# Negated row maxima from three reductions in an attention and expert-layer kernel

## The chip, the cores and the metric

The kernel runs on one core of a Trainium2 chip. The metric is the device time of one execution in microseconds. A core has TensorE (matmuls), VectorE, ScalarE, GpSimd (called POOL in the profile) and SyncE (SP), which here only issues DMA transfers; each engine works through its own list of instructions in order, and semaphores tie the lists together.

## The reference

Input x is 4 sequences of 2048 tokens with 512 features, in float32. The whole computation:

- xn is x normalised over its features (mean 0, variance 1).
- s is causal self-attention of xn: 16 heads of 32 features, rotary position embedding on queries and keys, scores divided by sqrt(32), softmax over the keys up to the query's own, times the values, then a 512 x 512 output matrix.
- g is silu of a mixture of 8 experts of xn: a router picks two experts for each token, each expert computes down(silu(gate(xn)) * up(xn)), and the two results are added with softmax weights.
- The output is x + s * g.

The softmax needs a maximum over each query's scores, so that the exponentials stay in range: exp((score - max) / sqrt(32)). The change is in how the negated maximum is made.

## The kernel before, in words

The program has five stages, one behind the other: `project` (normalisation, queries, keys, values and router logits), `route` (sorting of tokens by expert), `attend` (attention), `experts` and `combine`. The change is in `attend` alone, which lies between about 740 and 3086 us of the profiled execution.

`attend` runs 16 iterations (`NIT`), one for each batch and each group of 4 heads (`QUAD`). The 2048 queries of an iteration are four chunks of 512 (`CH`). Two kinds of score tiles are computed by TensorE:

- Score pieces (`scores`, L1077): 128 queries as partitions by up to 512 keys, into one of three PSUM banks (`s_psum`, `SU = 3`). VectorE reduces each piece to its maximum (L989, into `piece_max`). The bank is free again when that reduction is done (`s_used`), and L1077 waits for that.
- Transposed scores (L1100, with `maskT` on the diagonal by L1098): 128 keys as partitions by up to 512 queries, into `t_psum`. Here the negated maxima come in as two further rows of the contraction: rows 96 and 97 of `qt` hold the high and the low part of the negated maximum, against rows of ones in `kt`. ScalarE then only takes the exponential (L1048, into the ring `probsT` of 16 tiles). TensorE multiplies these by the values (L1110) and sums them over the keys with a matrix of ones (L1129); POOL adds tiles together ahead of that (L937), so that L1129 has fewer to do.

The two parts are needed because the matmul takes its operands in a rounded 32-bit form (float32r): the high part is the negated maximum rounded to it, the low part what the rounding left. When the last piece of a chunk has been reduced, VectorE makes them: L996 reduces the piece maxima to the row maximum, L1002 scales it by -1 into the high part, L1004 computes -max - high into the low part, and L1009 transposes both, each waiting for the one before. SP copies the transposed rows into `qt` (L885, 8 copies for a chunk). The order on each engine is written out by hand in `AttentionPlan`: an iteration has 40 rounds (4, 8, 12 and 16 for the four chunks), each with four transposed tiles "T" and, alternating with them, four score pieces "S" which belong to a round 19 later (`AHEAD`). So the maximum of a chunk is made some 19 rounds before the transposed scores that use it, partly in the iteration before. In the plan the maximum of chunk 2 is made around round 5; in the same rounds VectorE also inverts the sums of the previous iteration's last chunk (L1014, L1018, L1023), and POOL multiplies that chunk's output by them (L943). Iteration 0 has no iteration before it, and so lacks these.

TensorE's instructions run in the order of the plan: a score piece that has to wait for its bank holds up everything behind it, transposed tiles included. `qt` of a chunk is loaded by SP (L766), keys and values by L757 and L760.

Of the kernel before, what the change touches and what calls it, by code (L numbers as in the profile page):

```python
# [20 lines left out]
P = 128  # L21
# [3 lines left out]
TPC = CH // P  # L25
# [3 lines left out]
QUAD = P // DH  # L29
# [14 lines left out]
def build(nc, x, wqkvT, woutT, rwT, rb, wg, wu, wd, cos, sin, cmask, cmaskT, identb, ident, cst, out):  # L44
# [31 lines left out]
    with top:  # L76
        sb, _, _ = scope(top, "kept")
        ident_sb = sb("ident_sb", [P, P], f32)
        logits = sb("logits", [P, NT, E], f32)
        pos = sb("pos", [P, 2, NT], i32)  # L80
        wts = sb("wts", [P, 2, NT], f32)
        padpos = sb("padpos", [P, 2 * E], i32)
        blk_e = sb("blk_e", [1, NBLK], i32)

        project(nc, scope, x, wqkvT, rwT, rb, cos, sin, ident, ident_sb, logits, qk_d, v_d, xn_d)
        with ExitStack() as ctx:
            operands = AttentionOperands(nc, scope, ctx, qk_d, v_d, cmask, cmaskT, identb)
            route(nc, scope, cst, logits, pos, wts, padpos, blk_e, operands)
            attend(nc, scope, operands, xn_d, attn_d, xs_d, pos, padpos)
        experts(nc, scope, wg, wu, wd, xs_d, ys_d, ident_sb, blk_e)  # L90
        combine(nc, scope, x, woutT, attn_d, ys_d, pos, wts, out)
# [698 lines left out]
def reached(engine, sem, value):  # L790

    if not isinstance(value, int) or value > 0:
        engine.wait_ge(sem, value)
# [7 lines left out]
def attend(nc, scope, operands, xn_d, attn_d, xs_d, pos, padpos):  # L801
# [4 lines left out]
    f32, f32r, bf16 = mybir.dt.float32, mybir.dt.float32r, mybir.dt.bfloat16  # L806
    i32 = mybir.dt.int32
    ALU, ACT, AX = mybir.AluOpType, mybir.ActivationFunctionType, mybir.AxisListType.X
# [4 lines left out]
    p = AttentionPlan()  # L813
# [7 lines left out]
    with ExitStack() as ctx:  # L821
        sb, ps, sem = scope(ctx, "attend")
# [5 lines left out]
        zf = sb("z_inverse", [P, 2, CH], f32)  # L828
        ot = sb("attn_out", [P, 2, CH], f32)
        mx = sb("piece_max", [P, 2, QUAD, TPC, CPB], f32)  # L830
        m4 = sb("row_max", [P, 2, QUAD, TPC], f32)
        mneg = sb("neg_max_parts", [P, 2, 2, QUAD, TPC], f32r)
        mrow = sb("neg_max_turned", [P, 2, DH], f32)
        xrow = sb("xn_tile", [P, D], f32)
        place = sb("row_index", [P, 2], i32)
# [12 lines left out]
        m4_done, m_hi, m_lo, m_turned = (sem("row_max_done"), sem("neg_max_high"), sem("neg_max_low"),  # L848
                                         sem("neg_max_turned"))
# [8 lines left out]
        def iterations(engine, run):  # L858

            run(-1, p.part((1,)))  # L860
            run(0, p.part((0, 1)))
            with nc.Fori(1, NIT - 1, engines=bass.OrderedEngineSet([engine.engine]), hint_back_edge=True) as i:
                run(i, p.body)
            run(NIT - 1, p.part((-1, 0)))
            run(NIT, p.part((-1,)))
# [110 lines left out]
        @block.vector  # L976
        def _(dve):
            dve.wait_ge(started, 1)

            def run(it, part):  # L980
                for kind, ahead, n, k in part:
                    own = it + ahead
                    if kind == "S":
                        c, t, piece, hp = p.units[n]
                        h, i = 2 * hp + k, 2 * n + k
                        w = CH if piece < c else (t + 1) * P
                        s = c % 2
                        dve.wait_ge(s_full, own * 2 * NS + i + 1)
                        nc.vector.tensor_reduce(mx[:, s, h, t, piece:piece + 1], s_ps[i % SU][:, 0:w],  # L989
                                                AX, ALU.max).then_inc(s_used, 1)  # L990
                        if (t, piece, h) != (TPC - 1, c, QUAD - 1):
                            continue

                        done = own * CPB + c + 1
                        dve.wait_ge(s_used, own * 2 * NS + i + 1)
                        nc.vector.tensor_reduce(m4[:, s, :, :], mx[:, s, :, :, 0:c + 1], AX, ALU.max)\  # L996
                            .then_inc(m4_done, 1)

                        dve.wait_ge(m4_done, done)
                        top = m4[:, s, :, :]  # L1000
                        high, low = mneg[:, s, 0, :, :], mneg[:, s, 1, :, :]
                        nc.vector.tensor_scalar(high, top, -1.0, None, ALU.mult).then_inc(m_hi, 1)  # L1002
                        dve.wait_ge(m_hi, done)
                        nc.vector.scalar_tensor_tensor(out=low, in0=top, scalar=-1.0, in1=high.bitcast(f32),  # L1004
                                                       op0=ALU.mult, op1=ALU.subtract).then_inc(m_lo, 1)

                        reached(dve, m_in[s], (own * 2 + c // 2) * 128)
                        dve.wait_ge(m_lo, done)
                        nc.vector.transpose(mrow[:, s, :], mneg[:, s, :, :, :].bitcast(f32)  # L1009
                                            .rearrange("p j h t -> p (j h t)")).then_inc(m_turned, 1)  # L1010
                    elif kind == "R":
                        if k == 0:
                            dve.wait_ge(z_done, own * NZ + p.groups.index(("tri", n, TPC * n, TPC)) + 1)
                            nc.vector.transpose(zt[:, :, :].rearrange("p b j -> p (b j)"), z_ps[:, :])\  # L1014
                                .then_inc(z_cp, 1)
                        elif k == 1:
                            dve.wait_ge(z_cp, own * CPB + n + 1)
                            nc.vector.reciprocal(zr[:, :], zt[:, :, 0]).then_inc(inverted, 1)  # L1018
                        else:
                            dve.wait_ge(inverted, own * CPB + n + 1)  # L1020

                            reached(dve, ot_done, own * CPB + n - 1)
                            nc.vector.transpose(zf[:, n % 2, :].rearrange("p (b j) -> p b j", j=DH),  # L1023
                                                zr[:, :].rearrange("p (b o) -> p b o", o=1)
                                                .to_broadcast([P, CH // DH, DH])).then_inc(z_back, 1)

            iterations(dve, run)

        @block.scalar
# [500 lines left out]
```

## Time and profile before

| | |
|---|---|
| time, median of 3 runs | 4686.82 us (4682.15 to 4689.67) |
| the profiled execution: its own time, its span | 4686.36 us, 4684.7 us |
| TensorE busy (matmuls) | 4396.5 us, 94% of the span |
| VectorE busy | 3010.8 us, 64% |
| ScalarE busy | 2385.7 us, 51% |
| POOL busy | 2400.9 us, 51% |
| mean granted TensorE clock, as a share of 2.4 GHz | 0.967 |
| reductions L989 in `attend` | 2560, mean 604 ns |
| POOL sums L937 of 512 columns | 1024, mean 1209 ns |

The span is the time from the first to the last instruction; the execution's own time has a little around it. A busy TensorE is not TensorE at its peak. The granted clock is 1.00 at 2.4 GHz and 0.50 at 1.2 GHz. Idle time of an engine counts only where another one, in the end the last of the chain, waits for it.

### The profile page before, as it was taken

Reading aid. Unit: us, or ns where it says so; the run is one execution under the profiler, and the core shown is the slowest. Engines: PE = TensorE matmul, PEld = TensorE weight load, DVE = VectorE, ACT = ScalarE, POOL = GpSimd, SP = SyncE. Lnnn points to the kernel's source line nnn. Section 1 sums busy time; section 2 is a strip of 40 time slices with the busy share of each in tenths; the row PEclk is TensorE's granted clock in tenths of the full one; section 3 lists DMA queues with packets and bytes.
Section 4 is the critical chain, followed back from the end, with each engine's and each line's share of the span. In section 5 each row is a group of like instructions: output and inputs, shape, how many; then the busy total and the mean of one; then the engine's idle time right before and its main releaser. Section 6 shows DMA issues by size and latency. Waiting matters only on the chain. (4 is left out here: it accounts for less than half of the span.)

```text
span 4684.7 us, 95249 instructions
## 1 busy us (share of the span) xinstructions
PE 4396.5 (94%) x27420; PEld 2916.6 (62%) x27420; DVE 3010.8 (64%) x5276; ACT 2385.7 (51%) x4767; POOL 2400.9 (51%) x2520
## 2 busy tenths in 40 slices
PE   7999977999999999999999999979999999999888
PEld 5777754444444444444444454459999999999633
DVE  4555547767777677776777777636666666666565
ACT  2222222555555555555555555556666666666411
POOL 2333343777777777777777777731111111111353
PEclk9999986999999999999999999989999999999899
DMA  4555555323333133332333323147777777777797
GB/s 178 183 183 183 187 179 111 79 56 98 87 98 85 45 97 92 93 87 54 88 96 89 85 64 81 38 151 234 235 236 235 236 236 235 233 234 235 235 341 272
DMA packets 365131, 710.25 MB, mean 152 GB/s; under 512 B 37456, under 2 KB 70352, under 8 KB 358480
## 3 DMA queue, kind: packets, MB, share of 16 engines
q1 hardware_dynamic: 292544, 529.74, 38.4%
q0 software_dynamic: 26880, 88.10, 5.7%
q10 hardware_dynamic: 45456, 89.14, 5.1%
q8 instruction: 149, 2.44, 0.2%
q14 instruction: 102, 0.84, 0.1%
HBM read 495.05 MB, written 210.76 MB: 151 GB/s over the span
## 5 line engine op out<-in xcount | busy, mean ns | idle before, releaser
L1048 ACT ACTIVATE attend_probsT<-attend_t_psum 128x512 f32<-128x512 f32 (+3 forms) x2560 | 1261.6, 536 | 1088.9 <-PE attend_t_psum L1100 1019.7
L989 DVE TENSOR_REDUCE attend_piece_max<-attend_s_psum 128x1 f32<-128x512 f32 (+3 forms) x2560 | 1430.2, 604 | 560.7 <-PE attend_s_psum L1077 546.4
L937 POOL TENSOR_TENSOR attend_prob_sums<-attend_probsT 128x512 f32<-128x512 f32 (+1 forms) x1024 | 1210.1, 1209 | 542.1 <-ACT attend_probsT L1048 541.1
L1077 PE MATMUL attend_s_psum<-attend_operands_k_rows,attend_operands_q_rows 96*128 96x512 f32 (+3 forms) x2560 | 1043.0, 411 | 97.1 <-DVE attend_piece_max L989 95.8
L1100 PE MATMUL attend_t_psum<-attend_operands_q_rows,attend_operands_k_rows 98*128 98x512 f32 (+3 forms) x2560 | 1059.1, 416 | 3.4 <-ACT attend_probsT L1048 3.3
L1244 POOL TENSOR_TENSOR experts_hidden_part<-experts_hidden,experts_hidden_part 128x256 fp32r<-128x256 f32 x288 | 235.4, 817 | 1075.4 <-ACT experts_hidden_part L1286 1075.4
L1222 DVE TENSOR_TENSOR experts_weights_part<-experts_raw,experts_weights_part 128x512 fp32r<-128x512 f32 x876 | 629.8, 751 | 159.3 <-ACT experts_weights_part L1217 142.2
L1100 PEld LDWEIGHTS attend_t_psum<-attend_operands_q_rows,attend_operands_k_rows 98*128 98x128 f32 x2560 | 501.8, 196 | 311.9 <-ACT attend_probsT L1048 150.3
L1110 PE MATMUL attend_o_psum<-attend_probsT,attend_operands_v_blocks 128*32 128x512 f32 (+3 forms) x5120 | 614.7, 553 | 3.2 <-ACT attend_o_sum L1054 3.0
L1077 PEld LDWEIGHTS attend_s_psum<-attend_operands_k_rows,attend_operands_q_rows 96*128 96x128 f32 x2560 | 514.2, 201 | 150.4 <-DVE attend_piece_max L989 118.7
L1217 ACT ACTIVATE experts_weights_part<-experts_raw 128x512 fp32r<-128x512 f32 x876 | 506.2, 618 | 22.7 <-DMA experts_raw<-in_wg 21.6
L1329 PE MATMUL experts_gate_psum<-experts_xT_part,experts_weights_part 128*128 128x256 f32 x3456 | 467.7, 285 | 1.6 <-DVE experts_xT_part L1233 1.6
L1329 PE MATMUL experts_up_psum<-experts_xT_part,experts_weights_part 128*128 128x256 f32 x3456 | 462.4, 283 | 0.0
L1329 PEld LDWEIGHTS experts_gate_psum<-experts_xT_part,experts_weights_part 128*128 128x128 f32 x3456 | 439.5, 192 | 7.5 <-issue 2.0
L1329 PEld LDWEIGHTS experts_up_psum<-experts_xT_part,experts_weights_part 128*128 128x128 f32 x3456 | 436.2, 192 | 0.0
L1343 PE MATMUL experts_y_psum<-experts_weights_part,experts_hidden_part 128*128 128x512 f32 x1728 | 405.3, 390 | 0.0
L422 PE MATMUL project_qk_half<-project_xT_part,project_w_part 128*128 128x512 f32 x1536 | 375.7, 398 | 0.0
L1343 PEld LDWEIGHTS experts_y_psum<-experts_weights_part,experts_hidden_part 128*128 128x128 f32 x1728 | 319.8, 188 | 63.4
L1260 DVE TENSOR_TENSOR experts_hidden<-experts_up_psum,experts_gate 128x256 f32<-128x256 f32 x288 | 120.0, 417 | 333.8 <-ACT experts_gate L1282 333.8
L422 PEld LDWEIGHTS project_qk_half<-project_xT_part,project_w_part 128*128 128x128 f32 x1536 | 283.8, 188 | 64.6
L937 POOL TENSOR_TENSOR attend_prob_sums<-attend_prob_sums,attend_probsT 128x256 f32<-128x256 f32 (+1 forms) x512 | 287.4, 593 | 8.5 <-ACT attend_probsT L1048 6.4
L312 POOL TENSOR_TENSOR project_rotated<-project_rope_products 128x512 f32<-128x512 f32 x64 | 82.8, 1294 | 369.4 <-DVE project_rope_products L288 282.5
(134 smaller groups left out, 4311.2 us busy)
## 6 DMA issues: line engine op xcount, KB each, us to landing
experts_raw<-in_wg SPq DMA_DIRECT2D x73, 1024.0 KB, 5.2
experts_raw<-in_wu SPq DMA_DIRECT2D x73, 1024.0 KB, 5.1
experts_raw<-in_wd SPq DMA_DIRECT2D x73, 1024.0 KB, 6.2
attend_operands_k_rows<-kT_parts SPq DMA_DIRECT2D x48, 1024.0 KB, 13.8
attend_operands_q_rows<-qT_parts SPq DMA_DIRECT2D x192, 256.0 KB, 5.5
experts_x_rows<-sorted_rows SPq DMA_DIRECT2D x73, 512.0 KB, 7.4
expert_rows<-experts_y_rows ACTq DMA_DIRECT2D x72, 512.0 KB, 7.7
qT_parts<-project_rotated_part SPq DMA_DIRECT2D x128, 256.0 KB
```

Source lines behind the costliest of these rows:

```text
L422: last = nc.tensor.matmul(qkp[2 * (r % 2) + h][:, :], w[w2][:, k, col:col + P], xT[n][a][:, k, :], start=m == 0, stop=m == 3 * KD - 1)
L937: nc.gpsimd.tensor_tensor(dst, first, pt[:, b % PR, 0:w], ALU.add).then_inc(added, 1)
L989: nc.vector.tensor_reduce(mx[:, s, h, t, piece:piece + 1], s_ps[i % SU][:, 0:w], AX, ALU.max).then_inc(s_used, 1)
L1048: nc.scalar.activation(pt[:, i % PR, 0:w], t_ps[i % TR][:, 0:w], ACT.Exp, scale=SCALE)\
L1077: last = nc.tensor.matmul(dst[:, 0:w], qt[c][0:KQ, h, t * P:(t + 1) * P], kt[par][0:KQ, h, piece * CH:piece * CH + w], start=piece < c, st ...
L1100: nc.tensor.matmul(dst[:, 0:CH - off], kt[par][0:KM, k, kb * P:(kb + 1) * P], qt[c][0:KM, k, off:CH], start=not diag, stop=True, skip_grou ...
L1110: last = nc.tensor.matmul(o_ps[h * DH:(h + 1) * DH, off:CH], vt[par][:, kb, h * DH:(h + 1) * DH], pt[:, (n * QUAD + h) % PR, 0:CH - off], ...
L1217: nc.scalar.activation(wp[n][0][:, m, k, :], raw[:, m, k, :], ACT.Copy).then_inc(w_hi, 1)
L1222: nc.vector.tensor_tensor(wp[n][1][:, m, k, :], raw[:, m, k, :], wp[n][0][:, m, k, :].bitcast(f32), ALU.subtract).then_inc(w_lo, 1)
L1244: nc.gpsimd.tensor_tensor(hp[n][1][:, k, :], hid[:, k, :], hp[n][0][:, k, :].bitcast(f32), ALU.subtract).then_inc(h_lo, 1)
L1329: last = nc.tensor.matmul(dst[:, 0:BLK], wp[n][w2][:, m, k, f * P:(f + 1) * P], xT[n][a][:, k, :], start=s == 0, stop=s == 3 * KD - 1)
L1343: last = nc.tensor.matmul(yps[t][:, :], hp[n][a][:, k, t * P:(t + 1) * P], wp[n][w2][:, 2, k, :], start=k == 0 and s == 0, stop=k == KD - ...
```

## The change

The two tiles `row_max` and `neg_max_parts` become one of the same total size, with three slots: the maximum, the high part and the low part. The operations are then

- A: the maximum of the pieces, as before, into slot 0;
- B: the same reduction with its result negated, into slot 1 in float32r, so that it comes out rounded: the high part. It reads the pieces and not A's result, and has no wait;
- C: a sum over the two slots 0 and 1, negated: -(max + high), the low part, in slot 2. It waits for A and B.

The transposition then reads slots 1 and 2. The semaphores are the same ones.

```diff
-        m4 = sb("row_max", [P, 2, QUAD, TPC], f32)
-        mneg = sb("neg_max_parts", [P, 2, 2, QUAD, TPC], f32r)
+        mparts = sb("max_and_neg_parts", [P, 2, 3, QUAD, TPC], f32r)
...
-                        nc.vector.tensor_reduce(m4[:, s, :, :], mx[:, s, :, :, 0:c + 1], AX, ALU.max)\
+                        pieces = mx[:, s, :, :, 0:c + 1]
+                        nc.vector.tensor_reduce(mparts[:, s, 0, :, :].bitcast(f32), pieces, AX, ALU.max)\
                             .then_inc(m4_done, 1)
-
+                        nc.vector.tensor_reduce(mparts[:, s, 1, :, :], pieces, AX, ALU.max, negate=True)\
+                            .then_inc(m_hi, 1)
                         dve.wait_ge(m4_done, done)
-                        top = m4[:, s, :, :]
-                        high, low = mneg[:, s, 0, :, :], mneg[:, s, 1, :, :]
-                        nc.vector.tensor_scalar(high, top, -1.0, None, ALU.mult).then_inc(m_hi, 1)
                         dve.wait_ge(m_hi, done)
-                        nc.vector.scalar_tensor_tensor(out=low, in0=top, scalar=-1.0, in1=high.bitcast(f32),
-                                                       op0=ALU.mult, op1=ALU.subtract).then_inc(m_lo, 1)
+                        nc.vector.tensor_reduce(mparts[:, s, 2, :, :].bitcast(f32),
+                                                mparts[:, s, 0:2, :, :].bitcast(f32).rearrange("p j h t -> p h t j"),
+                                                AX, ALU.add, negate=True).then_inc(m_lo, 1)
...
-                        nc.vector.transpose(mrow[:, s, :], mneg[:, s, :, :, :].bitcast(f32)
+                        nc.vector.transpose(mrow[:, s, :], mparts[:, s, 1:3, :, :].bitcast(f32)
```

## Rows read from the trace of the kernel before

**Rows 1.** The page, its first part: busy us, share of the span, instructions.

```profile
PE 4396.5 (94%) x27420; PEld 2916.6 (62%) x27420; DVE 3010.8 (64%) x5276; ACT 2385.7 (51%) x4767; POOL 2400.9 (51%) x2520
```

**Rows 2.** Waits, 760 to 3030 us: us in total, times, longest us.

```profile
PE attend_s_psum L1077 <- DVE attend_piece_max L989: 95.2, 23, 6.3
...
ACT attend_probsT L1048 <- POOL attend_prob_sums L937: 34.3, 32, 1.3
```

**Rows 3.** VectorE by form, `attend`: busy us, mean ns of one, idle us before.

```profile
L989 DVE TENSOR_REDUCE attend_piece_max<-attend_s_psum 128x1 f32<-128x256 f32 x252 | 104.8, 421 | 49.3 <-PE attend_s_psum L1077 39.2
...
L1002 DVE TENSOR_SCALAR attend_neg_max_parts<-attend_row_max 128x16 fp32r<-128x16 f32 x64 | 94.8, 1482 | 2.2
...
L989 DVE TENSOR_REDUCE attend_piece_max<-attend_s_psum 128x1 f32<-128x128 f32 x252 | 71.1, 287 | 65.5 <-PE attend_s_psum L1077 65.4
...
L1004 DVE SCALAR_TENSOR_TENSOR attend_neg_max_parts<-attend_row_max,attend_neg_max_parts 128x16 fp32r<-128x16 f32 x64 | 11.2, 175 | 2.2
...
L996 DVE TENSOR_REDUCE attend_row_max<-attend_piece_max 128x16 f32<-128x48 f32 x16 | 3.3, 203 | 0.6
...
L996 DVE TENSOR_REDUCE attend_row_max<-attend_piece_max 128x16 f32<-128x32 f32 x16 | 3.0, 186 | 0.6
```

**Rows 4.** Timeline, round 5 of one iteration: start us, us, engine; idle before in brackets.

```profile
2089.97 0.50 PE L1100 MATMUL attend_t_psum<-attend_operands_q_rows,attend_operands_k_rows 98*128 98x512 f32 x1
...
2090.75 1.28 POOL L943 TENSOR_TENSOR attend_attn_out<-attend_o_sum,attend_z_inverse 128x512 f32<-128x512 f32 x1
...
2090.95 0.20 DVE L996 TENSOR_REDUCE attend_row_max<-attend_piece_max 128x16 f32<-128x48 f32 x1
...
2091.18 5.76 DVE L1002 TENSOR_SCALAR attend_neg_max_parts<-attend_row_max 128x16 fp32r<-128x16 f32 x1
...
2091.99 4.91 POOL L937 TENSOR_TENSOR attend_prob_sums<-attend_probsT 128x512 f32<-128x512 f32 x4
...
2097.39 2.46 DVE L989 TENSOR_REDUCE attend_piece_max<-attend_s_psum 128x1 f32<-128x512 f32 x4
...
2098.11 0.80 PE L1077 MATMUL attend_s_psum<-attend_operands_k_rows,attend_operands_q_rows 96*128 96x512 f32 x1 [6.25 <-DVE attend_piece_max L989]
...
2101.98 0.57 PE L1100 MATMUL attend_t_psum<-attend_operands_q_rows,attend_operands_k_rows 98*128 98x512 f32 x1
```

**Rows 5.** Timeline, round 5 of iteration 0.

```profile
792.83 0.50 PE L1100 MATMUL attend_t_psum<-attend_operands_q_rows,attend_operands_k_rows 98*128 98x512 f32 x1
...
793.32 0.20 DVE L996 TENSOR_REDUCE attend_row_max<-attend_piece_max 128x16 f32<-128x48 f32 x1
...
794.12 5.00 POOL L937 TENSOR_TENSOR attend_prob_sums<-attend_probsT 128x512 f32<-128x512 f32 x4 [0.46 <-ACT attend_probsT L1048]
...
794.88 0.19 PEld L1077 LDWEIGHTS attend_s_psum<-attend_operands_k_rows,attend_operands_q_rows 96*128 96x128 f32 x1 [0.58 <-DVE attend_piece_max L989]
...
796.95 0.50 PE L1100 MATMUL attend_t_psum<-attend_operands_q_rows,attend_operands_k_rows 98*128 98x512 f32 x1
```

**Rows 6.** Windows, 8 us after a hold: busy us by engine, granted clock, DMA.

```profile
1082.30:1090.30 8.00, 8.00 (x34) 3.31 (x34) 5.02 (x8) 2.28 (x4) 0.00 (x0) 0.62 0.86 172
...
1227.80:1235.80 8.00, 8.00 (x38) 3.37 (x39) 5.16 (x9) 2.58 (x6) 0.00 (x0) 0.75 0.80 166
```

**Rows 7.** Timeline, first L1100 of rounds 6 and 7, two iterations.

```profile
1086.14 0.80 PE L1100 MATMUL attend_t_psum<-attend_operands_q_rows,attend_operands_k_rows 98*128 98x512 f32 x1
...
1090.22 0.50 PE L1100 MATMUL attend_t_psum<-attend_operands_q_rows,attend_operands_k_rows 98*128 98x512 f32 x1
...
2105.12 0.50 PE L1100 MATMUL attend_t_psum<-attend_operands_q_rows,attend_operands_k_rows 98*128 98x512 f32 x1
```

**Rows 8.** Timeline, copies of the maxima; first L1100 of round 12.

```profile
2098.94 5.00 SPq L885 DMA_DIRECT2D attend_operands_q_rows<-attend_neg_max_turned  x8
...
2121.97 0.49 PE L1100 MATMUL attend_t_psum<-attend_operands_q_rows,attend_operands_k_rows 98*128 98x512 f32 x1
```

**Rows 9.** Line L885, all its copies: time from issue to landing.

```profile
DMA to landing us min/median/max: 1.6/1.7/5.7
```

## The prediction, made before the changed kernel was run

> **What bounds the kernel now.** The page shows TensorE busy for 94% of the span, so time is to be found where TensorE stands still [rows 1]. I then read the waits of the attention stage (760 to 3030 us): TensorE's scores matmul L1077 waits for VectorE 95.2 us, in 23 waits, the longest 6.3 us [rows 2]. That is the largest wait of TensorE on another engine there, and its size asks what VectorE does for 6 us at a time.
>
> VectorE's instructions by form answer it. The scaling L1002, which the change removes, works on 16 numbers a partition like its neighbour L1004. L1004 has a mean of 175 ns, L1002 one of 1482 [rows 3]. A few executions must carry all of it: 94.8 - 64 x 0.175 = 83.6 us of excess, and at the 5.58 us too many of the one below that is 15 executions.
>
> The timeline around one of them shows what it is doing [rows 4]. VectorE's reduction L996 starts at 2090.95 and takes 0.20 us. The scaling starts at 2091.18 and ends at 2096.94. POOL meanwhile runs without a pause: its multiplication L943 from 2090.75 to 2092.03, then four sums L937 from 2091.99 to 2096.90. The scaling ends 0.04 us after POOL does. Nothing semaphores tell connects the two, so it is a hold between VectorE and POOL that lasts until POOL runs dry. TensorE's next scores matmul has to wait for a bank that VectorE has not emptied: it starts at 2098.11, after 6.25 us of idling. It then runs at 0.80 us instead of 0.40: the granted clock is at its lower level (1.2 GHz) after the idling. The windows of 8 us from that matmul on have a mean clock of 0.74 to 0.76 in eight of the 15 cases and of 0.60 to 0.62 in the other seven [rows 6].
>
> It is the maximum of chunk 2 (L996 reads 48 numbers there), which in each iteration falls on the fifth round (counted from 0) of TensorE's plan, where POOL has the previous iteration's output (L943) in its queue. Iteration 0 has no previous output, and so is a copy of the same place without the hold: POOL's burst of sums there begins at 794.12, after an idle moment, and the reduction L996 at 793.32 is followed by an ordinary chain [rows 5].
>
> **The change part by part.** For each of 64 chunk maxima, one reduction, a scaling and a two-input operation become three reductions, A, B and C. Waits: B needs nothing, C waits for A and B, the transposition waits for C. No queue, buffer size, DMA or other engine's instruction changes.
>
> *The hold.* It goes if reductions are not held by POOL. They are not: L996 ran its 0.20 us inside POOL's L943 [rows 4], and the piece reductions from PSUM run beside POOL all through the stage. From the Trainium skill's page "SBUF — State Buffer", section "Who interferes with whom": VectorE's scaling can enter a mode that takes the port pair shared with GpSimd, a two-input operation from SBUF contends with GpSimd's reads, and a reduction on this chip never contends. By that, removing the scaling alone could have passed the hold on to L1004, which goes too. The same section says that the loser is blocked for the whole of the other's instruction; by that alone the scaling would be free at 2092.03 and the change worth 15 x 0.85 = 13 us, an estimate that the row of 5.76 us contradicts.
>
> *What round 5 costs then.* I measure it on TensorE, from its first L1100 matmul of round 5 to that of round 6. With the hold: 2089.97 to 2101.98, 12.01 us [rows 4]. Iteration 0 without: 792.83 to 796.95, 4.12 us [rows 5]. But VectorE is later in the ordinary iterations: L996 starts 0.98 us after the round does, against 0.49, because it also turns the previous iteration's sums. TensorE waits 0.58 us for it already in iteration 0, so I add the difference of 0.49: 4.61 us. Gain: 7.40 us, of which 5.58 are the hold and the rest is the clock that no longer falls. Fifteen times: 111.0 us. If the difference costs nothing it is 7.89, 118.4 us; if the clock still falls, 5.58, 83.7 us.
>
> *Round 6.* In the seven cases with the lower mean clock the half level reaches into round 6: 1086.14 to 1090.22, 4.08 us, against 3.14 in the other kind (2101.98 to 2105.12) [rows 4, 7]. Seven times 0.94: 6.6 us more.
>
> *The chain itself.* B reads what A reads: 0.203 us for the 48 numbers of chunk 2 [rows 3]. C reads 32 numbers into 16; the nearest row is L996 from 32, 0.186 us [rows 3], though C's pairs lie 16 numbers apart, which no row shows. Below I take L1004's 0.175, above the 0.287 of a reduction of 128 numbers from PSUM. Instead of two handovers of 0.03 us (2091.15 to 2091.18) there is one, and B, which waits for nothing, may overlap A's end: four piece reductions of about 0.67 us take 2.46 us, so each starts some 0.08 before the last one's end [rows 4]. Before: 0.03 + 0.175 + 0.03 + 0.175 = 0.41 us behind A. After: -0.08 + 0.203 + 0.03 + 0.186 = 0.34, and 0.44 with C at 0.287. So a chain between 0.08 us shorter (C at 0.175) and 0.03 longer; I take 0.07 shorter at the 15 places known to gate TensorE, 1.1 us; at all 64 the ends are -5 and +2 us.
>
> The skill's page "VectorE: DVE Perf Modes", section "The perf-mode tier table", speaks against the swap: it has fp32 tensor_scalar at the double rate and tensor_reduce only at the single one. By rows, busy time alone grows by 0.203 + 0.186 - 0.350 = 0.039 us, 2.5 us over 64, on an engine that is idle for over a third of the span.
>
> *What is late next.* Three things were covered by the hold and are now 7.4 us closer to their users. POOL's four sums end at 2096.90, as they depend on nothing held. Round 6 would start at about 2094.6, round 8, which reuses the ring slots of these sums, two rounds later, at about 2101: spare 4 us. The copies of the maxima from SP are issued from 2098.94 in 5.00 us and land at the most 5.7 us later, by 2109.7; round 12, which reads them, started at 2121.97 and would at 2114.5 [rows 8, 9]: spare 5 us. K and V of the next iteration are for a later round still. So nothing takes it back.
>
> The sum: 111.0 + 6.6 + 1.1 = 118.7 us. The profiled execution took 4686.36 us (span 4684.7), the median of the runs is 4686.82, 0.5 us more; either way 4568 us.
>
> **Rivals.**
> 1. *POOL becomes the gate* (gain smaller). If round 6 had to wait for POOL's four sums, it would begin at 2096.9 instead of 2101.98: 5.1 us saved, 15 x 5.1 + 6.6 = 83 us, 4603 us. For it: POOL is busy without a gap there. Against: ScalarE's waits for POOL come to 34.3 us in 32 waits, none over 1.3 [rows 2]; and in iteration 0 POOL ended the same sums at 799.12, 6.29 us after round 5 began, while round 6 had begun at 4.12 [rows 5]; now it is 6.93 against 4.61.
> 2. *The hold stays and meets B or C*: then what POOL holds up is not the scaling but whatever VectorE runs from SBUF to SBUF next. It ends when POOL runs dry, at the same moment: 4686 us, within 2. For it: only one instruction of one line was ever held, so other forms have been tried at few such moments. Against: L996 ran 0.2 us before the scaling, with POOL busy.
> 3. *Slower*: the hold stays as in 2, and C's stride makes it slow in all 64 chains. It decides from C = 0.186 + 0.07 + 9.4 / 64 = 0.40 us on; at the 0.421 us of a reduction of 256 numbers, eight times C's [rows 3], it adds (0.421 - 0.186 - 0.07) x 64 = 10.6 us: 4697 us. No row of a small reduction from SBUF comes near it.
>
> **How the numbers follow.** Forecast 0.83, rival 1 0.08, rival 2 0.06, rival 3 0.03. The forecast's own range is 4686 - 118.4 - 6.6 - 5 = 4556 to 4686 - 83.7 = 4602 us. Stretched to 4604 it takes in rival 1, and leaves out 0.09 for rivals 2 and 3: I give 4555 to 4604. A difference of 0.2% (9.4 us) is what this kernel's measurement can tell from none. Faster: 0.83 + 0.08 = 0.91; same 0.06; slower 0.03.
>
> **What would show it.** Right: none of the three reductions longer than about 0.3 us; TensorE's waits for VectorE at L1077 down from 95.2 us to some 10, none over 1 us; the granted clock at 1.00 through all of iterations 1 to 15; round 5 near 4.6 us, and an iteration 7.4 us shorter in the one kind and 8.3 in the other. Rival 1 would show as waits of ScalarE or TensorE on L937 of 2 us, fifteen times; rival 2 as 15 reductions of over 5 us; rival 3 as C over 0.4 us. The forecast is wrong if the attention stage's end moves by less than 84 us.

## The result, and the profile after

The changed kernel took 4571.64 us (median of 4 runs, 4571.08 to 4575.03), against 4688.24 us before (the three runs ahead and a fourth): a ratio of 0.9755, 95% interval 0.9738 to 0.9772. The forecast was 4568, with a range of 4555 to 4604. The profiled execution took 4571.08 us, its span is 4569.4.

VectorE's instructions by form, in the attention stage of the changed kernel (busy us, mean ns | idle us before), answer to [rows 3]. L996 is A, L998 B and L1002 C:

```profile
L1002 DVE TENSOR_REDUCE attend_max_and_neg_parts<-attend_max_and_neg_parts 128x16 f32<-128x32 f32 x64 | 12.0, 188 | 6.9
...
L996 DVE TENSOR_REDUCE attend_max_and_neg_parts<-attend_piece_max 128x16 f32<-128x48 f32 x16 | 3.2, 203 | 0.6
L998 DVE TENSOR_REDUCE attend_max_and_neg_parts<-attend_piece_max 128x16 fp32r<-128x48 f32 x16 | 3.1, 193 | 0.0
```

Where the scaling had 94.8 us for 64 executions, C has 12.0. TensorE's and ScalarE's waits (760 to 2910 us; total, times, longest) answer to [rows 2]. The 95.2 us, up to 6.3 each, have become 10.3, none over 0.7, and ScalarE waits no more for POOL than before:

```profile
ACT attend_probsT L1047 <- POOL attend_prob_sums L936: 26.0, 23, 1.3
...
PE attend_s_psum L1076 <- DVE attend_piece_max L988: 10.3, 16, 0.7
```

The timeline of round 5 in one iteration answers to [rows 4]:

```profile
2028.03 0.50 PE L1099 MATMUL attend_t_psum<-attend_operands_q_rows,attend_operands_k_rows 98*128 98x512 f32 x1
...
2028.80 1.28 POOL L942 TENSOR_TENSOR attend_attn_out<-attend_o_sum,attend_z_inverse 128x512 f32<-128x512 f32 x1
...
2029.00 0.20 DVE L996 TENSOR_REDUCE attend_max_and_neg_parts<-attend_piece_max 128x16 f32<-128x48 f32 x1
...
2029.12 0.19 DVE L998 TENSOR_REDUCE attend_max_and_neg_parts<-attend_piece_max 128x16 fp32r<-128x48 f32 x1
...
2029.42 0.19 DVE L1002 TENSOR_REDUCE attend_max_and_neg_parts<-attend_max_and_neg_parts 128x16 f32<-128x32 f32 x1
...
2029.71 0.21 DVE L1008 STREAM_TRANSPOSE attend_neg_max_turned<-attend_max_and_neg_parts 128x32 f32<-128x32 f32 x1
2029.85 2.47 DVE L988 TENSOR_REDUCE attend_piece_max<-attend_s_psum 128x1 f32<-128x512 f32 x4
...
2030.06 4.98 POOL L936 TENSOR_TENSOR attend_prob_sums<-attend_probsT 128x512 f32<-128x512 f32 x4
...
2030.58 0.49 PE L1076 MATMUL attend_s_psum<-attend_operands_k_rows,attend_operands_q_rows 96*128 96x512 f32 x1 [0.64 <-DVE attend_piece_max L988]
...
2032.65 0.50 PE L1099 MATMUL attend_t_psum<-attend_operands_q_rows,attend_operands_k_rows 98*128 98x512 f32 x1
...
2035.72 0.50 PE L1099 MATMUL attend_t_psum<-attend_operands_q_rows,attend_operands_k_rows 98*128 98x512 f32 x1
```

POOL is as busy as before, from 2028.80 to 2035.04, and the three reductions run inside that time without any hold, and so does the transposition L1008 behind them. Round 5 takes 2032.65 - 2028.03 = 4.62 us, round 6 the 3.07 behind it. The granted clock (the first number behind the engines') is 1.00 from iteration 1 nearly to the end of the stage; the other window is the only later stretch of the lower level before the stage ends:

```profile
916.00:2841.00 1925.00, 1913.15 (x13032) 957.49 (x13028) 1373.17 (x2642) 1127.41 (x2302) 1549.36 (x1656) 1.00 0.35 88
2841.00:2846.00 5.00, 3.94 (x22) 1.33 (x22) 0.67 (x2) 1.88 (x5) 2.90 (x3) 0.66 0.00 2
```

From the first transposed-score matmul to the last, the stage takes 2189 us (774.8 to 2963.7 at their starts) instead of 2308 (773.4 to 3081.3): 119 us less, where the sum had 118.7. The span shrank by 115.3 only; 1.4 us are lost ahead of the first of these matmuls and 2.2 behind the last, in stages that the change does not touch. That is no more than chance gives: in the traces of the twelve runs below, in which nothing ahead of the stage differs, the first of these matmuls starts at 769.7 to 779.9 us.

### The profile page after: what moved, and what is told of

The parts are those of the page before. It is cut to its first block and busy times, and to the rows that moved or that the text cites. A ratio compares the mean times of both kernels' runs of the same rounds, so it can differ in the third digit from the quotient of the medians.

```text
span 4569.4 us, 95313 instructions
## 1 busy us (share of the span) xinstructions
PE 4363.9 (96%) x27420; PEld 2907.9 (64%) x27420; DVE 2920.3 (64%) x5276; ACT 2382.5 (52%) x4767; POOL 2402.9 (53%) x2520
## 5 line engine op out<-in xcount | busy, mean ns | idle before, releaser
L1109 PE MATMUL attend_o_psum<-attend_probsT,attend_operands_v_blocks 128*32 128x512 f32 (+3 forms) x5120 | 601.8, 542 | 3.2 <-ACT attend_o_sum L1053 3.0
```

Of the source, the lines that this page charges most:

```text
L1109: last = nc.tensor.matmul(o_ps[h * DH:(h + 1) * DH, off:CH], vt[par][:, kb, h * DH:(h + 1) * DH], pt[:, (n * QUAD + h) % PR, 0:CH - off], ...
```

## The experiments

All are compared with runs of the kernel before on the same chip, 4684.5 to 4686.3 us in the median. "C", "B" and "the scaling" are those of the prediction.

**Only the scaling replaced (e1).**

```diff
-                        nc.vector.tensor_reduce(mparts[:, s, 2, :, :].bitcast(f32),
-                                                mparts[:, s, 0:2, :, :].bitcast(f32).rearrange("p j h t -> p h t j"),
-                                                AX, ALU.add, negate=True).then_inc(m_lo, 1)
+                        nc.vector.scalar_tensor_tensor(out=mparts[:, s, 2, :, :], in0=mparts[:, s, 0, :, :].bitcast(f32),
+                                                       scalar=-1.0, in1=mparts[:, s, 1, :, :].bitcast(f32),
+                                                       op0=ALU.mult, op1=ALU.subtract).then_inc(m_lo, 1)
```

> The changed kernel with its old two-input operation in place of reduction C; only the scaling is replaced, by reduction B. Theory (POOL holds up the scaling and nothing else of the chain): the two-input operation takes 0.18 us in all 64 chains and the time is 4572 us, within 5. Rival (what POOL holds up is any VectorE operation with two inputs in SBUF, too): the two-input operation starts 0.5 us later than the scaling did, meets the same busy POOL and is held for 5.4 us fifteen times; 4683 to 4690 us.

4680.48 us, ratio 0.9985 (0.9974 to 0.9997): nearly all of the loss is still there. The timeline:

```profile
2088.44 1.29 POOL L942 TENSOR_TENSOR attend_attn_out<-attend_o_sum,attend_z_inverse 128x512 f32<-128x512 f32 x1
...
2088.77 0.19 DVE L998 TENSOR_REDUCE attend_max_and_neg_parts<-attend_piece_max 128x16 fp32r<-128x48 f32 x1
...
2089.07 5.58 DVE L1002 SCALAR_TENSOR_TENSOR attend_max_and_neg_parts<-attend_max_and_neg_parts 128x16 fp32r<-128x16 f32 x1
...
2089.70 4.91 POOL L936 TENSOR_TENSOR attend_prob_sums<-attend_probsT 128x512 f32<-128x512 f32 x4
```

My theory fell and the rival held: B runs at once, the two-input operation behind it is held to 2094.65, POOL's end. Before the change it came behind the scaling, when POOL had run dry, and so never showed the hold. In the Trainium skill, "SBUF — State Buffer", section "Who interferes with whom", an operation with two SBUF inputs contends with GpSimd's reads; this run agrees, with 5.58 us.

**Only the two-input operation replaced (e2).**

```diff
-                        nc.vector.tensor_reduce(mparts[:, s, 1, :, :], pieces, AX, ALU.max, negate=True)\
-                            .then_inc(m_hi, 1)
                         dve.wait_ge(m4_done, done)
+                        nc.vector.tensor_scalar(mparts[:, s, 1, :, :], mparts[:, s, 0, :, :].bitcast(f32), -1.0, None,
+                                                ALU.mult).then_inc(m_hi, 1)
```

> The changed kernel with its old scaling in place of reduction B; only the two-input operation is replaced, by reduction C. Theory: the scaling is held as before, 5.6 us fifteen times, and the time is 4688 us, within 5. Rival (it takes the pair of scaling and two-input operation, or the old tiles, for the hold to come about): 4572 us.

4687.87 us, ratio 1.0001 (0.9990 to 1.0013): no gain. The line of the scaling (durations least/median/longest):

```profile
L999 DVE TENSOR_SCALAR attend_max_and_neg_parts<-attend_max_and_neg_parts x64: 174/174/5782, 738.4 to 3024.0; 128x16 fp32r<-128x16 f32 x64
```

So replacing the scaling alone gains 0.15% (0.03 to 0.26%), replacing the two-input operation alone nothing, and both together 2.5%. The change works because it replaces both.

**The changed kernel with an unused scaling (e3), and with an unused copy (e8)**, of the 16 row maxima, between B and C.

```diff
+                        nc.vector.tensor_scalar(spare[:, s, :, :], mparts[:, s, 0, :, :].bitcast(f32), -1.0, None,
+                                                ALU.mult).then_inc(spared, 1)
+                        dve.wait_ge(spared, done)
...
+                        nc.vector.tensor_copy(spare[:, s, :, :], mparts[:, s, 0, :, :].bitcast(f32)).then_inc(spared, 1)
+                        dve.wait_ge(spared, done)
```

> The changed kernel with a scaling of the row maximum added between B and C, whose result nothing uses (C waits for its end). Theory: the scaling is held for 5.5 us in fifteen of 64 chains, and one operation of 16 numbers brings the whole loss back: 4688 to 4692 us. Rival (the loss came from something else that the change moved): the added operation costs 0.2 us a chain, of which TensorE sees 16 at the most: 4572 to 4576 us.

> The changed kernel with an unused copy of the 16 row maxima within SBUF on VectorE, between B and C. Theory of the skill's page on SBUF (a copy takes the shared port pair as the scaling does): held for 5.7 us fifteen times, 4686 us, within 5. Rival (only the scaling's arithmetic form is held): 0.2 us, 4572 to 4576 us.

4686.21 us (ratio 0.9997, 0.9986 to 1.0008) and 4686.54 us (1.0002, 0.9991 to 1.0013). One small operation whose result nobody reads brings the whole loss back. The two lines:

```profile
L1003 DVE TENSOR_SCALAR attend_spare<-attend_max_and_neg_parts x64: 164/174/5781, 740.7 to 3028.8; 128x16 fp32r<-128x16 f32 x64
```

```profile
L1003 DVE CAST attend_spare<-attend_max_and_neg_parts x64: 165/175/5778, 741.5 to 3025.5; 128x16 fp32r<-128x16 f32 x64
```

**The kernel before with POOL's multiplication two rounds later (e4).**

```diff
-            put(end + 4, 3.7, "O", c)
-            put(end + 4, 3.8, "U", c)
+            put(end + 6, 3.7, "O", c)
+            put(end + 6, 3.8, "U", c)
```

> The kernel before, VectorE's chain unchanged, with POOL's output multiplication (and its store) two rounds later in the plan. Then POOL has an idle moment when the scaling of chunk 2 comes: its sums before it end at 2090.78 and the next begin at 2091.99, while the scaling begins at 2091.18 and ends 0.18 us later. Theory (the hold needs a POOL that is busy when the scaling comes): no scaling over 0.2 us, 4572 us, within 6. Rival (the hold is tied to the place in the program, whatever POOL does): 4688 us.

4602.55 us (two runs), ratio 0.9823 (0.9790 to 0.9857). The hold does depend on a busy POOL: no scaling took over 0.18 us. But 31 us of the loss stayed, which neither theory had:

```profile
2048.41 0.17 DVE L1002 TENSOR_SCALAR attend_neg_max_parts<-attend_row_max 128x16 fp32r<-128x16 f32 x1
2048.49 4.95 POOL L937 TENSOR_TENSOR attend_prob_sums<-attend_probsT 128x512 f32<-128x512 f32 x4 [0.49 <-ACT attend_probsT L1048]
2048.61 1.18 DVE L1004 SCALAR_TENSOR_TENSOR attend_neg_max_parts<-attend_row_max,attend_neg_max_parts 128x16 fp32r<-128x16 f32 x1
...
2050.76 0.64 PE L1077 MATMUL attend_s_psum<-attend_operands_k_rows,attend_operands_q_rows 96*128 96x512 f32 x1 [1.67 <-DVE attend_piece_max L989]
```

The first sum now starts 0.32 us behind L996 (2048.17) and not 1.04 as before, since POOL no longer has L943 in front of it, and the two-input operation meets it. It is held 1.18 us, to the end of the first of four sums, and not to the end of all four. That opened the question when POOL lets go.

This hold is less than half of what stayed. It lengthens TensorE's wait at this place from 0.64 us to 1.67, in fifteen iterations 15 us. The rest is the clock. In twelve of the fifteen iterations it fell to its lower level behind this wait, and in the other three (1, 8 and 15) it did not, though the wait was as long. The 6 us behind it in iterations 8 and 9 (the granted clock stands as above):

```profile
1912.70:1918.70 6.00, 6.00 (x37) 2.94 (x38) 4.96 (x9) 2.44 (x5) 3.92 (x4) 1.00 1.09 302
2050.80:2056.80 6.00, 6.00 (x29) 2.34 (x33) 3.89 (x7) 1.81 (x4) 3.87 (x4) 0.72 1.11 309
```

Rounds 5 and 6 together take 8.7 us in the three and 10.3 in the twelve, against 7.7 in the changed kernel. So 15 x 1.0 = 15 us are the hold and 12 x 1.6 = 19 the clock; together they are the 34.5 us by which the stage is longer in this trace than in the changed kernel's (2223.4 us against 2188.9).

**One more instruction in POOL's run of work (e5).**

```diff
                         nc.gpsimd.tensor_tensor(ot[:, n % 2, :], of[:, n % 2, :], zf[:, n % 2, :], ALU.mult)\
                             .then_inc(ot_done, 1)
+                        reached(pool, spared, own * CPB + n)
+                        nc.gpsimd.tensor_tensor(spare[:, :], zero[:, :], zero[:, :], ALU.add).then_inc(spared, 1)
```

> The kernel before with one more addition of 512 columns on POOL, unused, right behind each output multiplication, so between that and the four sums that held the scaling. Theory (the hold ends when POOL's unbroken run of work ends): the scaling of chunk 2 takes 5.76 + 1.25 = 7.0 us, and the time grows by 15 x 1.25 = 19 us to 4705 us, within 6. Rival (the hold lasts for a fixed number of POOL instructions or ends at the same moment whatever is queued): scaling 5.8 us or less, 4687 us.

4699.06 us, ratio 1.0028 (1.0016 to 1.0040): slower by 13 us by the ratio and 15 by the medians, less than the 19 forecast, as the addition took 1.03 us and not 1.25. The hold grew by 0.96 us, to 6.72, and ends with the sixth POOL instruction (2103.40 + 4.91 = 2108.31, against 2108.34), so the rival is out:

```profile
2101.62 6.72 DVE L1006 TENSOR_SCALAR attend_neg_max_parts<-attend_row_max 128x16 fp32r<-128x16 f32 x1
2102.40 1.03 POOL L948 TENSOR_TENSOR attend_spare<-attend_zero_rows 128x512 f32<-128x512 f32 x1
2103.40 4.91 POOL L939 TENSOR_TENSOR attend_prob_sums<-attend_probsT 128x512 f32<-128x512 f32 x4
```

**When POOL lets go (e9, e10, e11).** Three looks at the changed kernel with an unused scaling, once in each iteration, at other moments of POOL's run. The edit of e9; e10 and e11 have that of e4 too, and in e11 the condition is `c == 2`, behind C:

```diff
+                        if (c, t, piece, h) == (3, 0, 0, 0):
+                            reached(dve, spared, own)
+                            nc.vector.tensor_scalar(spare[:, :, :], mparts[:, 0, 0, :, :].bitcast(f32), -1.0, None,
+                                                    ALU.mult).then_inc(spared, 1)
```

> The changed kernel with an unused scaling behind the first piece reduction of chunk 3, so about 0.4 us into the first of POOL's four sums, which follow the output multiplication without a pause. It asks when POOL lets go, after the two-input operation of e4 was let in behind one sum. Theory A (POOL lets go only where its run of work ends): held to the end of the fourth sum, 4.6 us, and TensorE idles over 3 us in each iteration. Theory B (VectorE is let in behind the instruction that is running when it comes, unless that is the output multiplication): about 0.9 us.

> As e9, with POOL's output multiplication two rounds later as in e4, so that the first of the four sums begins on an idle POOL; the scaling comes about 1.1 us after that sum's start, near its end. Theory A: held to the end of the fourth sum or of the multiplication behind it, 4 to 5.2 us. Theory B: under 0.4 us. Theory C (VectorE gets in only if it comes early in the first instruction after POOL was idle): as A.

> As e10, but with the unused scaling right behind C at the maximum of chunk 2, so about 0.3 us after the start of that first sum. Theory A: 4.8 us or more. Theories B and C: about 1.1 us.

In the first (e9), the scaling of an ordinary iteration comes 0.34 us into the first sum, which follows L944 without a pause, and is held through all four. In iteration 0 there is no L944; there the first sum begins after an idle moment, the scaling comes 0.61 us into it, and is let in at its end, though the second sum follows at once:

```profile
1078.15 1.28 POOL L944 TENSOR_TENSOR attend_attn_out<-attend_o_sum,attend_z_inverse 128x512 f32<-128x512 f32 x1
...
1079.41 4.95 POOL L938 TENSOR_TENSOR attend_prob_sums<-attend_probsT 128x512 f32<-128x512 f32 x4
...
1079.75 4.63 DVE L994 TENSOR_SCALAR attend_spare<-attend_max_and_neg_parts 128x16 fp32r<-128x16 f32 x1
```

```profile
796.70 3.76 POOL L938 TENSOR_TENSOR attend_prob_sums<-attend_probsT 128x512 f32<-128x512 f32 x3 [1.02 <-ACT attend_probsT L1053]
...
797.31 0.69 DVE L994 TENSOR_SCALAR attend_spare<-attend_max_and_neg_parts 128x16 fp32r<-128x16 f32 x1
```

The other two have the multiplication later, so that the first sum begins on an idle POOL in every iteration. Early in that sum (e11, 0.20 us after its start) the scaling is held to its end, 1.10 us; late in it (e10, 1.12 us after its start) hardly at all:

```profile
1075.27 4.96 POOL L938 TENSOR_TENSOR attend_prob_sums<-attend_probsT 128x512 f32<-128x512 f32 x4 [0.46 <-ACT attend_probsT L1053]
1075.47 1.10 DVE L1010 TENSOR_SCALAR attend_spare<-attend_max_and_neg_parts 128x16 fp32r<-128x16 f32 x1
```

```profile
1067.56 4.99 POOL L938 TENSOR_TENSOR attend_prob_sums<-attend_probsT 128x512 f32<-128x512 f32 x4 [0.46 <-ACT attend_probsT L1053]
...
1068.68 0.18 DVE L994 TENSOR_SCALAR attend_spare<-attend_max_and_neg_parts 128x16 fp32r<-128x16 f32 x1
```

Theory A falls by the runs from idle, B by the ordinary iterations of the first run. Of C the part "from idle" holds and the part "only early" falls. What all these cases have in common: VectorE is let in behind an instruction that POOL began after an idle moment, and if it comes when POOL is already in a run without a pause, not before the run ends. Why is not shown. The operations held to the run's end all came at the eighth or ninth of POOL's operations in a row, those let in before it at the first; an arrival at the second or third was not tried. The times of single executions were 4659.14, 4564.52 and 4597.43 us.

**The same idling without POOL (e6, e7).** The changed kernel with an unused reduction of a constant tile behind C, at the maximum of chunk 2 only.

```diff
+                        if c == 2:
+                            dve.wait_ge(zeroed, 1)
+                            reached(dve, spared, own)
+                            nc.vector.tensor_reduce(spare[:, :], zero[:, :].rearrange("p (o d) -> p o d", o=1)
+                                                    .to_broadcast([P, 10, D]), AX, ALU.max).then_inc(spared, 1)
```

> The changed kernel with an unused VectorE reduction over 5120 numbers (about 5.4 us by the rate of the 512-number rows) behind C, at the maximum of chunk 2 alone, in all 16 iterations; nothing meets POOL. Theory (the loss was TensorE's idling plus the clock that fell after it, whatever held VectorE): 16 x (5.4 + 1.8) = 115, and 7 more in round 6: about 4694 us, within 10, with the granted clock at its lower level after each. Rival (the clock's fall belonged to the meeting with POOL): 16 x 5.4 = 86, 4658 us.

The second has 5 in place of 10:

> As the run before, with 2560 numbers, about 2.7 us. If an idling of 3.4 us leaves the clock where it is: 16 x 2.7 = 43, 4615 us. If it falls as after 6 us: 16 x (2.7 + 1.8) = 72 and up to 7 more, 4643 to 4651 us. No theory of mine decides between the two; it sizes the clock's part of the loss.

4684.34 us (ratio 0.9997, 0.9986 to 1.0008) and 4640.17 us (0.9899, 0.9870 to 0.9928). TensorE's waits for VectorE in the two, then the window of 6 us behind one of them in each (granted clock as above):

```profile
PE attend_s_psum L1083 <- DVE attend_piece_max L990: 93.6, 17, 5.8
```

```profile
PE attend_s_psum L1083 <- DVE attend_piece_max L990: 50.9, 17, 3.2
```

```profile
2099.10:2105.10 6.00, 6.00 (x22) 2.62 (x23) 3.16 (x6) 1.07 (x2) 0.00 (x0) 0.50 1.08 230
```

```profile
1931.80:1937.80 6.00, 6.00 (x23) 2.65 (x24) 3.26 (x6) 1.04 (x2) 1.88 (x2) 0.53 1.13 281
```

The clock is at its lower level behind an idling of 3.2 us as behind one of 5.8 (other iterations of the two kernels have a mean of 0.72 and 0.62 in such a window). Against the changed kernel the runs lose 112.7 and 68.5 us, 7.04 and 4.28 for each of 16 places. The idling itself grew from 0.64 us by 5.20 and 2.53 (longest gaps of 5.84 and 3.17), so the clock costs about 1.8 us in both. By the stage's length in the traces (2303.8 and 2261.6 us against 2188.9) it is 2.0 in both; the second kernel has only two runs, 8.5 us apart. The idling's length sets the first part of the price and hardly the second. The rival (the clock fell because of POOL) is out, as POOL is met nowhere. My 4694 was 10 us too high: 16 x (5.4 - 5.20) = 3 us are the idling, which grew by less than the reduction takes; the rest is not accounted for.

**The last waits of the changed kernel (e12).**

```diff
-            for k, r in enumerate((2, 3, 3)):
+            for k, r in enumerate((2, 2, 2)):
```

> The changed kernel with VectorE's inversion and turning back of the sums (L1017, L1022) one round earlier in the plan, so that VectorE comes to the maximum of chunk 2 less late. TensorE's last waits for VectorE there (16 of 0.64 us) should shrink by up to 0.45 us in 15 iterations: 7 us, 4565 us. Rival: the 0.95 us only fall on another round's piece reductions: 4572 us.

4572.76 us (4563.66 to 4576.76), against 4571.64 of the changed kernel in its own runs: no difference. The gap of 0.64 us is gone, but the waits only spread. Weight loads for the scores (760 to 2910 us), first of the changed kernel, then of this one:

```profile
PEld attend_s_psum L1076 <- DVE attend_piece_max L988: 30.2, 44, 1.1
```

```profile
PEld attend_s_psum L1076 <- DVE attend_piece_max L988: 32.1, 83, 0.6
```

The rival was right: an earlier place of the inversion moves the wait to other rounds. Summed over the iterations, round 5 became 7.4 us shorter and round 4 1.6, rounds 3 and 7 together 7.0 longer.

## Why the prediction came out, and the step that missed

- **The hold.** That it is gone with three reductions is shown by the forms and the timeline above. That it comes from the kind of operation, and from any of three kinds (scaling, copy, two inputs), by e1, e2, e3 and e8. That it takes a busy POOL, by e4.
- **"A hold that lasts until POOL runs dry"** was right for this place, and too general. Behind a POOL instruction that began from idle VectorE is let in after that one (1.18, 1.10 and 0.69 us). The sum did not need more than the place itself, whose length the trace had shown.
- **Round 5.** Forecast 4.61, measured 4.62, so 12.01 - 4.62 = 7.39 us for each of 15. The copy of the place in iteration 0 and the 0.49 us added for VectorE's lateness were both right; e12 took that lateness away, and there round 5 took 4.12 us, as in iteration 0.
- **Round 6.** 3.07 us, and no longer two kinds of iteration: the lower clock level is gone from all of them, and an iteration is 7.3 to 7.6 us shorter in the one kind and 8.4 to 8.6 in the other. In e6 and e7 the idling alone brings the lower level back. The term was too small, 6.6 us where the fifteen iterations gave 8.0: its 0.94 was read in one iteration, while the seven took 4.08 to 4.17 us, and most of the other eight lost a little too (up to 3.18).
- **The chain** is the step that missed. I had it 0.07 us shorter; L996 to the next piece reduction takes 0.85 us against 0.86 (2090.95 to 2097.39 less the 5.58 of the hold, [rows 4]). B does overlap A, and B and C took 0.193 and 0.188 us where 0.203 and 0.186 were assumed; but C starts 0.11 us behind B's end (2029.31 to 2029.42), not 0.03, in the mean 6.9 / 64 = 0.108. It waits for A and then for B. Two waits alone are not the reason: in e3 and e8 C has two as well and starts 0.03 us behind the operation before it. The distance is 0.10 to 0.11 for C here, for the two-input operation of e1 and for the transposition, and in all of these the wait that ends last stands behind another one; in e3 and e8 it stands first. The stage's first two transpositions have no other wait in front (`reached` sets none for 0), and start 0.03 us behind C. Why this matters stays open. Worth 1 us in all, of 119.
- **The sum** met the stage's 119 us by some luck. Over all iterations round 5 gave 110.9 us (the sum had 111.0), round 6 8.0 (6.6) and all other rounds together 0.1 (the chain's 1.1): what was missing in the chain came from round 6.
- **What is late next.** Nothing: ScalarE's waits for POOL fell from 34.3 to 26.0 us, and no wait for a DMA came up. Rival 1 is out by that, rival 2 by the forms, rival 3 by C's 0.188 us.

The forecast time was 3.6 us low, as much as the profiled execution lost outside the stage; the four runs before alone lie 7.7 us apart.

## What to carry to other kernels

When a small VectorE operation has a mean far above its neighbours', look at what POOL does in the same microseconds: no semaphore and no releaser shows this wait. Replace every operation of the chain that can be held, as the next one in line takes the hold over (4680 and 4688 us for either half, 4572 for both). A place in the program that runs once without its neighbour, such as the first iteration, prices a removal better than the length of the stall: 7.4 us here, against 5.6 of hold.

## What was not expected of the hardware

An operation of 16 numbers waited behind up to six POOL instructions in a row, 6.72 us, and yet behind only one (1.10 us) where that one had begun on an idle POOL. The section "Who interferes with whom" of the Trainium skill's "SBUF — State Buffer" says that the loser is blocked for the whole of the other's instruction; one instruction was measured in the second case, five and six in the first. And the clock's part of the price was about the same, some 2 us, behind an idling of 3.2 us as behind 5.8; behind one of 1.67 us (e4) it was 1.6 us in twelve iterations and nothing in three.
